# A Mamba and feed-forward block on eight cores: the last load of C is issued before, not after, the last two weight pieces

### Which function is being tuned?

```python
def _mamba(x, in_w, conv_w, conv_b, xproj_w, dt_w, dt_b, Alog, Dp, out_w):
    xz = x @ in_w.T
    xi, z = jnp.split(xz, 2, axis=-1)
    xc = causal_depthwise_conv(xi, conv_w)               # 4 taps
    u = silu(xc + conv_b)
    x_dbl = u @ xproj_w.T
    dt, Bm, Cm = split(x_dbl, (8, 16, 16))
    delta = softplus(dt @ dt_w.T + dt_b)
    dA = exp(einsum('bld,dn->bldn', delta, -exp(Alog)))
    dBu = einsum('bld,bln,bld->bldn', delta, Bm, u)
    # h = dA * h + dBu over time;  y_t = sum over the states of h * C_t
    return (y + u * Dp) * silu(z) @ out_w.T

def block(x):                      # two such passes, forward and on the flipped sequence
    out = concat([mamba_fw(x) + x, flip(mamba_bw(flip(x)) + flip(x))]) @ proj_w.T + proj_b
    return layernorm(out) * ln_w + ln_b

def ffn(x):
    h = silu((x @ w1.T) * s1) * ((x @ w2.T) * s2)
    h = gelu((h @ h1.T) * t1)
    h = gelu((h @ h2.T) * t2)
    return (h @ w3.T) * s3

# x: 16 sequences of 256 tokens, 128 channels; 256 inner channels, 16 states, 512 hidden
x = x + layernorm(block(layernorm(x)))
x = x + layernorm(ffn(layernorm(x)))
```

### What does the change do?

One step of SyncE's list moves by two places: the four transfers that load C of the second sequence and direction 1 are issued before the two halves of `h2_t`. No transfer, instruction, buffer or wait is added or taken away.

```diff
     "sp": steps("affine c00 cl00 dstore01 ffn0 rep_direct rep01 dstore02 c01 rep02 ffn1 cl01 ffn2 ffn3 dstore03 c10 rep03 "
-                 "dstore10 rep10 c11 dstore13 cl10 dstore12 dstore11 rep13 rep11 rep12 ffn4 ffn5 cl11 out0 out1 out2"),
+                 "dstore10 rep10 c11 dstore13 cl10 dstore12 dstore11 rep13 rep11 rep12 cl11 ffn4 ffn5 out0 out1 out2"),
```

### What does the profiler show before the change?

One profiled execution on the slowest core, in us unless ns is written; L12 is line 12 of the kernel. 1 busy time (PEld: TensorE's weight loads), 2 busy tenths in 40 slices (PEclk: granted clock), 3 DMA queues, 4 the chain that ended last, 5 costly groups with the idle time before them and its releaser, 6 DMA issues.

```text
span 163.7 us, 7203 instructions; the slowest of 8 cores (157.9 to 163.7 us)
## 1 busy us (share of the span) xinstructions
PE 145.0 (89%) x3090; PEld 113.1 (69%) x3090; DVE 121.1 (74%) x202; ACT 116.7 (71%) x271; POOL 97.6 (60%) x86
## 2 busy tenths in 40 slices
PE   7897979699978979779954999999989999999990
PEld 7774648576756656548732876858667798999990
DVE  2297299999979999899963699997998956550014
ACT  6288679999899996799793649995699025734140
POOL 6101894999769999995853049999947332100002
PEclk9999999999999999999999699999999999999999
DMA  3784836284444266594360000000000000000001
GB/s 72 105 227 55 178 106 154 82 224 87 105 157 132 72 177 187 156 188 146 87 175 6 0 4 4 4 4 4 6 2 0 4 4 0 0 14 22 0 0 32
DMA packets 7915, 12.21 MB, mean 75 GB/s; under 512 B 2044, under 2 KB 5444, under 8 KB 7884
## 3 DMA queue, kind: packets, MB, share of 16 engines
q1 hardware_dynamic: 7884, 11.76, 28.5%
HBM read 10.25 MB, written 1.25 MB: 70 GB/s over the span
## 4 chain that ended last, share of the span: by engine, by line
PE 75%; DVE 11%; issue 7%; ACT 3%; DMA 2%; SPq 1%; DVEq 0%; ACTq 0%
PE dbu L918 21%; PE bank L1061 13%; PE y L937 9%; DVE prod L858 5%; PE bank L1053 4%; DVE u L776 3%; PE dbu L1061 3%; PE y L930 3%; PE bank L1019 3%; PE bank L1029 2%; DMA tap_rows<-in_taps_dram 2%; PE bank L896 2%; PE bank L1067 2%; PE bank L1038 2%; ACT L567 1%
## 5 line engine op out<-in xcount | busy, mean ns | idle before, releaser
L543 POOL TENSOR_TENSOR prod<-prod,c_rep 128x1024 f32<-128x1024 f32 (+1 forms) x38 | 73.8, 1963 | 10.6 <-DVE prod L858 5.0
L858 DVE TENSOR_TENSOR_SCAN prod<-decays,dbu 128x1024 f32<-128x1024 f32 (+1 forms) x32 | 63.3, 2008 | 6.4 <-PE dbu L918 4.9
L668 ACT ACTIVATE decays<-delta_rep,a_rep 128x255 f32<-128x255 f32 (+2 forms) x152 | 56.2, 456 | 7.9 <-issue 7.8
L918 PE MATMUL dbu<-b_on_diagonals,du_t 64*32 64x128 f32 x2048 | 40.6, 279 | 8.9 <-issue 5.6
L918 PEld LDWEIGHTS dbu<-b_on_diagonals,du_t 64*32 64x32 f32 x2048 | 29.3, 107 | 20.7 <-issue 13.1
L446 POOL TENSOR_TENSOR rstd<-var_eps,minus_half 128x1 f32<-128x1 f32 (+1 forms) x14 | 8.5, 609 | 48.5 <-DVE var_eps L717 48.3
L567 ACT ACT_TABLE_LOAD x20 | 25.7, 1283 | 1.1 <-PEq L1128 0.7
L937 PE MATMUL y<-prod,fold 128*32 128x256 f32 (+1 forms) x320 | 15.9, 341 | 0.0
L776 DVE SCALAR_TENSOR_TENSOR u<-bank,tap_columns,u 128x255 f32<-128x255 f32 (+2 forms) x24 | 11.1, 480 | 5.7 <-ACT u L607 5.1
L851 DVE TENSOR_TENSOR_SCAN prod<-decays,state_between_stretches,dbu 128x128 f32<-128x128 f32 x32 | 12.5, 458 | 1.7 <-issue 1.0
L937 PEld LDWEIGHTS y<-prod,fold 128*32 128x32 f32 x320 | 10.1, 113 | 4.2
(11 more groups left out here) (114 smaller groups left out, 190.9 us busy)
## 6 DMA issues: line engine op xcount, KB each, us to landing
delta_rep<-delta_rows SPq DMA_DIRECT2D x28, 128.0 KB, 3.0
c_rep<-c_rows SPq DMA_DIRECT2D x16, 128.0 KB, 4.1
h_t<-in_h_t_dram SPq DMA_DIRECT2D x4, 512.0 KB, 5.5
delta_rows<-delta SPq DMA_DIRECT2D x7, 128.0 KB
w_t<-in_w_t_dram SPq DMA_DIRECT2D x3, 256.0 KB, 5.5
x_tok<-in_x_dram SPq DMA_DIRECT2D x2, 128.0 KB, 3.1
in_t<-in_in_t_dram SPq DMA_DIRECT2D x2, 128.0 KB, 3.5
prod<-in_out_w_dram SPq DMA_DIRECT2D x1, 256.0 KB, 4.5
```

The costliest lines, as they stand in the source:

```text
L543: nc.gpsimd.tensor_tensor(state(u), state(u), CR[:, s, d, :, l:l + n], ALU.mult).then_inc(pool_prod_ready, 1)
L668: i_ = act_fn(DA[:, u % NDA, pitch * k + 1:pitch * k + 1 + hi - lo], delta_, ACT.Exp, scale=AR[:, NR * q + r, k:k + 1])
L858: nc.vector.tensor_tensor_scan(h_, a_, b_, 0.0, ALU.mult, ALU.add).then_inc(scan_done, 1)
L918: i_ = mm(o, DUT[rows, q, g, DW * r:DW * (r + 1)], DG[rows, d, g, j:NS // 2:NJ, :], start=True, stop=True)
```

### How long did it take before?

| | |
|---|---|
| time, median of 3 | 164.71 us (164.54 to 166.04) |
| profiled execution: own time / span of its slowest core | 165.44 us / 163.7 us (core 3) |
| span of cores 0 to 7, us | 161.2, 160.6, 158.6, 163.7, 158.7, 159.3, 157.9, 159.1 |
| busy, core 3: PE / DVE / ACT / POOL | 89% / 74% / 71% / 60% |
| chain that ended last: PE / DVE / issue / ACT / DMA | 75% / 11% / 7% / 3% / 2% |
| mean DMA share on core 3, 82 to 85 us / 85 to 88 us | 0.70 / 0.13 |
| from issue to landing, 66 to 92 us: `h_t` piece / `c_rep` transfer, medians | 6.1 us / 5.9 us |
| first matmul that reads the `h2_t` pieces, core 3 | 127.2 us |

### Did it help?

Change in run time: -1.0%.

| | before | after |
|---|---|---|
| median of 20 executions each, in the same job | 164.77 us (162.33 to 177.12) | 162.58 us (160.75 to 164.50) |
| ratio, 95% interval | | 0.990 (0.9856 to 0.9945) |
| profiled execution: own time / span of its slowest core | 165.44 / 163.7 us | 161.47 / 159.7 us (core 4) |
| longest stall of TensorE within unit 24, any core | 3.22 us (core 3) | 1.49 us (cores 4 and 6) |
| granted clock of core 3, mean | 0.990 | 0.998 |

What follows compares the result with a forecast made beforehand. TensorE was taken to bound the kernel (89% busy). Data waits summed to 0 and a smaller instruction stall took off a weighted 1.2 us: 164.7 - 1.2 = 163.5 us, range 161.7 to 165.4.

Steps and rivals of the forecast that it cites:

- No gain by earlier data: Loads of C and h2_t: no reader waits for their data, so C 6 us earlier directly brings 0.
- The stall is a late instruction packet: TensorE, unit 24, core 3: 3.22 us idle read as instructions arriving late behind 1 MB of h2_t and C.
- How much is left: Unit 24 on core 3: with only 512 KB moving there, the stall shrinks by 1 to 3 us.
- The term that was mis-sized: Slowest core's gain from the smaller unit 24 stall: 1.2 us taken off, capped at 2.5 us by core 0.
- The way to the other side: At 74 to 80 us C and first h2_t half delay an instruction fetch, old stall stays: +2.5, 167.2 us.

### Why was the prediction right?

The main cause: in the kernel before, the second half of `h2_t` and C flow together as 1 MB at 80 to 86 us, TensorE's instructions come by DMA too, and one 16 KB packet of them then starts up to 5.1 us late. TensorE stood 3.22 us within unit 24 on the slowest core and ran 3.4 us at half clock soon after. The change takes C out of that burst. The longest stall within unit 24 fell to 1.49 us and the time by 1.0% (interval 0.55 to 1.44%). Late packets come elsewhere in the kernel too, and with less data in flight.

- **No gain by earlier data.** The prediction said that neither C nor the `h2_t` halves were waited for. Right. The product of unit 24 waited for a norm on VectorE before and after (2.00 and 1.99 us). With C held back until both halves had landed, so that it was issued at 82.06 us instead of 78.72, the kernel took 162.35 us against 164.81 us, ratio 0.987: the gain came with C later than ever. A second run says less: with C at about 81 us and both `h2_t` loads left out, no core stalled in unit 24 either, but the ratio was 0.9975 (0.9922 to 1.0028) and that of the medians 0.982, so its time decides nothing.
- **The stall is a late instruction packet.** The prediction read it from an idle time of 3.22 us between two matmuls between which the program waits for nothing, beside a DMA share of 0.70. Right. The instruction packet of core 3 started at 85.4 us, as the burst ended, and TensorE went on at 88.0 us. With early C but 512 KB of further transfers put where C had been, the ratio was 0.997 (0.992 to 1.003), and a stall of 1.81 us stood in unit 26, behind the next instruction packet. That fits, but the interval overlaps the change's (0.9856 to 0.9945), and the slowest core of that execution (162.1 us) had lost more to a half clock at 72.65 us, before the further transfers. With both `h2_t` loads left out and C early, no core stalled in unit 24 and the ratio was 0.988.
- **How much is left.** The prediction let the stall shrink by 1 to 3 us. Right: the longest shrank by 1.73 us (3.22 to 1.49), and it now stands on other cores; on core 3 it is gone. What is left has its own cause: with the new order C and the first half of `h2_t` flow together. What decides is when the packet is due. On six cores it was due at 79.9 to 81.1 us, when nearly all of that data had moved (by 80 to 81.5 us), and it came at most 1.7 us late. On cores 4 and 6 it was due at 79.5 and 78.4 us and that data moved until about 82.5 and 81.5 us: it came 3.7 and 3.5 us late, and before the second half had gone out at all (83.71 and 82.50 us).
- **The term that was mis-sized** is the gain, taken as 1.2 us and capped at 2.5 us by the span of core 0 in one execution. Measured was 1.6 us by the ratio and 2.2 us by the medians. Two things were left out. First, the half clock that came after the stall: from 89.5 to 92.9 us at 0.50, which cost core 3 about 1.2 us (9.9 us for a stretch that the other cores ran in 8.5 to 8.7 us). Second, a cap taken from one execution is no cap: the stall falls on other cores in other executions. Core 0, which set it at 161.2 us, had itself run at half clock from 72.2 to 75.6 us. That 163.5 us still fell within 1 us of the measured 162.6 us is partly luck: 1.2 us was a weighted guess at one core's stall, with these two terms left out. Over all executions on record by core the share of cores over 161.5 us fell from 21 and 28% (two chips) to 4%, the median core by only 1.0 us (160.1 to 159.05).
- **The way to the other side** was a second stall of the old one's size at 74 to 80 us beside the old one (167.2 us). No core of the profiled execution had both, and none stood still for more than 0.5 us between 74 and 80 us. But its mechanism, C and the first half of `h2_t` as a new burst, is what left the two stalls of 1.49 us.

What the Trainium skill states on this: "Runtime: NRT & Kernel Launch", section "Instruction fetch mechanics", says that the sequencer refills its instruction memory by DMA in blocks of 16 KiB on a queue of its own, and that the cost of crossing a block is mostly hidden. The trace agrees on the size (24 packets, 0.39 MB) and on the cost for most packets; for the one behind the 1 MB burst it shows 3.22 us of stall, so here the measurement decides. "DMA: Bandwidth & Descriptors", section "Queues, rings and completion order", says that each DMA engine goes round between its queues a whole packet of up to 64 descriptors at a time. The 1 MB came from five transfers, one of `h2_t` and four of C; 0.95 MB of it moved in 302 packets as this trace counts them, about 19 for each of 16 engines (an estimate that spreads them evenly). The instruction packet started only after these. Whether a packet of the trace is one of that rule, and which engine carried what, no run here shows, so how the wait arises inside the queue stays open.

Open too: other packets come late as well. In the traces of the two kernels and of four variants (48 cores), measured against the earliest place at which each packet comes on any core, a packet was over 2 us late 51 times, with 0.27 to 1.0 MB of loads moving meanwhile each time; 8 of these were the fourteenth, 23 the fifth or sixth, at 38 to 49 us, far from the change. In the kernel before, core 4's sixth packet was 3.8 us late while one 512 KB weight piece and a 128 KB store were under way (0.48 MB moved), and a stall of 1.59 us followed; core 1 stood 2.21 us at 44 us. The changed kernel still has stalls of 0.91 to 1.38 us at 42 to 44 us on four cores. So it does not take a burst of 1 MB.

How much of the 1.0 us of the median core belongs to unit 24 stays open: in the two traces the stalls there come to 0.65 us before and 0.37 us after, as a mean of eight cores. So does what makes the clock fall. On core 3 the half clock began 1.5 us after the stall of 3.22 us had ended, and it is absent after the change; but elsewhere it came 2.4 us after a stall of 1.23 us, and it did not come after the one of 2.21 us.

### What carries over to other kernels?

In this kernel TensorE, with its thousands of short instructions, got them by DMA beside the data, and late ones stopped it. Look in the trace for idle time put down to "issue" inside a run of equal instructions, and see whether a large transfer was in flight; then order or space loads whose data nobody waits for yet, so that they don't overlap. Where the time is that of the slowest core, judge such a change by the tail over all cores and executions, not by the span of one core.

### What did the runs show of the hardware?

- TensorE's instructions come in packets of 16 KB, in the kernel before every 3.5 to 6.4 us in the dense stage (core 0, 40 to 105 us). Before and after the change the fourteenth could start 1.7 us late without harm; 2.4 us late gave a stall of 0.43 us, 5.1 us late one of 3.22 us. With the further loads behind the change, 2.0 us late gave 0.86 us.
- TensorE went on some 2.2 to 2.6 us after the late packet had started, in all five stalls of unit 24 in the traces before and after; with the further loads it took 3.4 us once.
- A joint burst of 1 MB (DMA share 0.77) delayed the packet by up to 5.1 us; 512 KB pieces, each issued after the one before had landed, by up to 2.9 us; no loads beside it, by at most 0.6 us. At 42 to 46 us another packet was 3.8 us late beside one 512 KB piece and a 128 KB store (kernel before, core 4).
- The granted clock fell to 0.50 for 3.4 us, 1.5 us after the stall of 3.22 us had ended; after stalls of 1.49 us (after the change, cores 4 and 6) it did not fall there. The length of the stall alone does not tell: with no `h2_t` loads and C early it fell for 3.4 us, 2.4 us after a stall of 1.23 us (core 0), and after the stall of 2.21 us in the kernel before (core 1) it did not.
